# A transformer block on eight cores: where the weight loads are issued and where the small splits stand

## The chip, the cores and the metric

The kernel is one program on all 8 NeuronCores of a Trainium2 chip. Two cores share one batch row: each takes half of the queries of that row and has all its keys. No core waits for another. The metric is the device time in microseconds of the slowest core. Engines in the profile: PE is TensorE (PEld its weight loads), DVE is VectorE, ACT is ScalarE, POOL is GpSimd, SP is SyncE, which here only issues transfers. A name with q (SPq, ACTq, POOLq) is the engine's sequencer issuing a transfer.

## What is computed

The reference is a post-norm block: attention with a block-sparse mask, then a mixture of experts (64 routed experts of width 64, top 8, and 2 shared ones of width 512). Inputs are float32, x is (4, 1024, 256), and each core computes 512 of the 4096 tokens.

```python
# cut to what matters
qkv = x @ w_qkv.T + b_qkv                      # 16 heads of 16
scores = einsum('bhqd,bhkd->bhqk', q * scale, k) + mask   # own block or a block 0 mod 24
x = layernorm(x + softmax(scores) @ v @ w_out.T + b_out)
probs = softmax(x @ router_w + router_b)
tw, ti = top_k(probs, 8)                        # weights normed to 1
ffn = sum_e gate_e * (silu(x @ w1[e] + b1[e]) @ w2[e] + b2[e]) + shared experts
out = layernorm(x + ffn)
```

The FFN is applied to every token of x.

## The kernel before

Every float32 operand is split into two float16 parts, high and low (high is the rounded value, low the rest), and each product is made of three float16 matmuls. A split is an ACT instruction that writes the high part (`input_high`, L452), then a DVE instruction that reads the raw value and the high part, both in SBUF, and writes the low part (`input_low`, L618). DVE's `small_lows` does the same for the router's weights (`rwl`, L634) and for `b2` (L636). For the experts' weights POOL does both, per group of 1 MB and in four pieces: four multiplications (L429), four copies to float16 (L432), four TENSOR_TENSORs for the low part (L435).

The order of each engine is the order of its code; semaphores tie them together. The stages:

1. SP issues the five input loads (L359); ACT issues five small ones (L472 to L475: biases, router weights, `b2`, hidden biases). PE projects keys and queries for four quads of heads, ACT and DVE evict them as high and low (`qk_high`, `qk_low`).
2. The projected parts are copied inside SBUF by transfers into stacks `ks` and `qz` (96 rows of parts per quad; `stack_keys` L344, `stack_queries` L353). SP issues group 0, then the queries of groups 1 and 2, then all of group 3; POOL issues the keys of groups 1 and 2. Group 0 is the first pair of quad 0, group 1 its second, group 2 is quad 1, group 3 quads 2 and 3. The rows 96 to 127 of the stacks are set by POOL's memsets (L409, L415).
3. PE makes maxima (L983, L987) of quad 0 and 1, which DVE reduces (L655). The row maxima of quad 0 are transposed and written back as a row of `qz` by two transfers of 4 KB (L369). Only then can PE compute the scores of quad 0 (L1030), after 24 maxima by the order of the code. Projections of values fill PE in between (L889). ACT takes the exponentials (L502), PE sums the values (L1056). The next quads follow in a software pipeline. The maxima wait for POOL's setup (`pe.wait_ge(s_pool, 4)`), whose last step is the identity `ident` (L421).
4. Output projection, residual, first layer norm (DVE L731 to L743, ACT L531), router, then the 40 chunks of hidden units; chunk c needs weight group c // 4. In the FFN PE is busy nearly throughout.

POOL_GROUPS = 6 of the 10 weight groups are loaded and split by POOL (`load_group` L396, `split_group`), with two buffers `graw[0]` and `graw[1]`; group g goes to `graw[g % 2]`. Groups 6 to 9 are split by ACT and DVE during the FFN.

The last input split, of the output weights (`OUT_STEP`), stands before the change with ACT behind all value evictions, and with DVE behind the row maxima of quad 3 (`max_rows`, L669), together with `small_lows`.

Of the kernel before, what the change touches and what calls it, by code (L numbers as in the profile page):

```python
# [11 lines left out]
def post_ln_block_kernel(  # L12
# [28 lines left out]
    ALU = mybir.AluOpType  # L41
# [5 lines left out]
    Q = NT * TB  # L47
# [104 lines left out]
    with ctx:  # L152
# [50 lines left out]
        b2h, b2l = (braw[:, 2 * Q + D // 2 * r:2 * Q + D // 2 * r + D // 2].bitcast(f16) for r in range(2))  # L203
# [8 lines left out]
        rwraw, b2raw = sb("rwraw", [128, KD, E])[:, :, :], sb("b2raw", [128, D])[:, :]  # L212
# [31 lines left out]
        s_hm = sem("head_masks_set")  # L244
        s_rpick = sem("row_pick_ready")
# [4 lines left out]
        s_split = sem("ffn_weight_split_steps")  # L250
        s_late = [sem(f"last_ffn_weights_loaded{r}") for r in range(2)]
# [104 lines left out]
        def _(sp):  # L356
            for n, (is_weight, k, cols) in enumerate(INPUT_LOADS):
                dst, src = (wa, w_attn) if is_weight else (xk, x_keys)
                sp.dma_start(dst[:, k, cols], src[:, k, cols]).then_inc(s_in[n], 16)  # L359
            stack_keys(sp, 0, s_stk[0])  # L360
# [33 lines left out]
        def _(pool):  # L394
# [3 lines left out]
            def split_bias(cols, n):  # L398
# [12 lines left out]
            pool.wait_ge(s_pool, 1)  # L411
            pool.wait_ge(s_blo, 2 * 16)
            split_bias(slice(0, B_OUT), 0)
            load_group(0)
            pool.memset(qz[KROWS:128, :, :, :, :].rearrange("p q c e n -> p (q c e n)").bitcast(f32), 0.0)\  # L415
                .then_inc(s_pool, 1)
            pool.wait_ge(s_pool, 2)
            split_bias(slice(B_OUT, BW), 1)
            pool.memset(ident[:, :], 0.0).then_inc(s_pool, 1)
            pool.wait_ge(s_pool, 3)  # L420
            pool.affine_select(out=ident[:, :], in_=ident[:, :], compare_op=ALU.not_equal, fill=1.0,  # L421
                               base=0, pattern=[[-1, 128]], channel_multiplier=1).then_inc(s_pool, 1)

            def split_group(g):
                src, high, low = graw[g % 2], gh[:, g, :], gl[:, g, :]
                done = 3 * NP * g
                pool.wait_ge(s_raw[g % 2], 16 * (g // 2 + 1))
# [5 lines left out]
                for n, cols in enumerate(W_PIECES):  # L433
                    pool.wait_ge(s_split, done + NP + n + 1)
                    pool.tensor_tensor(low[:, cols], src[:, cols], high[:, cols], ALU.subtract).then_inc(s_split, 1)  # L435
                pool.wait_ge(s_split, done + 3 * NP)
                if g + 2 < NG:
                    load_group(g + 2)

            pool.wait_ge(s_pool, 4)  # L440
            for group in range(1, len(STACK_GROUPS) - 1):
                stack_keys(pool, group, s_key[group])
            load_group(1)
# [4 lines left out]
        def _(act):  # L448
# [27 lines left out]
            for step in range(VALUE_STEP + 1):  # L476
                input_high(step)
            for n in range(6):
                qk_high(n)
            for n in range(4):  # L480
                values(n)
            input_high(OUT_STEP)
            act.wait_ge(s_small, 3 * 16)
# [853 lines left out]
```

## Time and profile before

| what | us |
|---|---|
| time, median of 3 runs | 220.59 |
| the runs | 219.92 to 222.27 |
| the profiled execution's own time | 218.38 |
| its span on the slowest core (core 2) | 216.6 |
| spans of the other cores | 204.1 to 209.2 |
| PE busy on core 2 | 186.0 (86%) |
| DVE busy | 129.0 (60%) |
| ACT busy | 108.9 (50%) |
| POOL busy | 77.9 (36%) |

The time is that of the slowest core. Busy shares are averages over all stages. The views used below are: the spans of the cores; the chain, which is the work that ended last, followed back from the last instruction (start in us, length in us, what); the timeline of an engine (start, length, engine, line, operation, output<-input, shapes, count, and in brackets how long the engine had been idle and what ended that); stretches of the span with each engine's busy time and the granted TensorE clock (1.00 is 2.4 GHz, 0.50 is 1.2 GHz); and the transfers, with the microseconds from issue to landing.

### The profile page before, as it was taken

The numbers are of one execution on the slowest core, as the hardware profiler recorded it, in microseconds if no ns is written. First come the engines' busy times: TensorE is split into PE (matmuls) and PEld (weight loads), VectorE is DVE, ScalarE is ACT, GpSimd is POOL, SyncE is SP. The second block draws the span as 40 slices with busy tenths as digits, with TensorE's granted clock in tenths as the row PEclk, the third lists the DMA queues.
The fourth block names the chain that finished last, engine by engine and source line by source line (L and its number), as shares of the span: only waits on it lengthen the run. The fifth ranks groups of instructions, "written<-read, shape, count | busy, mean of one in ns | idle before, by whom it ended". The sixth has DMA issues, their size and how long they took to land.

```text
span 216.6 us, 4264 instructions; the slowest of 8 cores (204.1 to 216.6 us)
## 1 busy us (share of the span) xinstructions
PE 186.0 (86%) x1740; PEld 125.3 (58%) x1740; DVE 129.0 (60%) x254; ACT 108.9 (50%) x171; POOL 77.9 (36%) x100
## 2 busy tenths in 40 slices
PE   0399754939999469997999999999999999999990
PEld 0146533516665337585867666666666666666680
DVE  4486962947796950116475543669777844444474
ACT  0638110235767305246795745666668544444452
POOL 6299998989999999100000000000000000000000
PEclk9999996797999955599999999999999999999998
DMA  5926799952324050500000189992580800000002
GB/s 90 296 73 219 164 244 215 242 154 103 113 88 171 27 185 12 194 3 0 3 0 3 24 198 211 213 236 115 197 185 18 186 3 0 0 3 0 0 3 97
DMA packets 8155, 23.21 MB, mean 107 GB/s; under 512 B 1268, under 2 KB 2036, under 8 KB 6856
## 3 DMA queue, kind: packets, MB, share of 16 engines
q1 hardware_dynamic: 6304, 13.72, 26.9%
q0 software_dynamic: 1392, 8.98, 13.1%
q8 instruction: 14, 0.23, 0.5%
q10 hardware_dynamic: 440, 0.24, 0.4%
q14 instruction: 5, 0.04, 0.1%
HBM read 19.11 MB, written 0.66 MB: 91 GB/s over the span
## 4 chain that ended last, share of the span: by engine, by line
PE 75%; DMA 11%; DVE 8%; ACT 1%; SPq 1%; issue 1%; DVEq 0%; ACTq 0%
PE ps L889 50%; PE ps L1030 6%; PE ps L1056 5%; DMA qz<-xk 4%; PE ps L898 4%; DMA qz<-mrl 3%; DMA xk<-x_keys 3%; PE ps L983 2%; DVE rwl L634 2%; PE ps L1043 2%; DVE xk L629 1%; SPq L353 1%; PE ps L987 1%; PE ps L1195 1%; PE ps L1004 1%
## 5 line engine op out<-in xcount | busy, mean ns | idle before, releaser
L889 PE MATMUL ps<-gh,probs 128*128 128x256 f16 x320 | 54.3, 273 | 0.0
L889 PE MATMUL ps<-xh,gh 128*128 128x512 f16 (+1 forms) x172 | 47.8, 364 | 0.7 <-ACT xh L514 0.7
L545 ACT ACTIVATE wa<-ps,bcol 128x512 f32<-128x512 f32 x40 | 27.3, 686 | 34.5 <-PE ps L889 34.5
L889 PE MATMUL ps<-gl,probs 128*128 128x256 f16 x160 | 43.6, 273 | 0.0
L889 PEld LDWEIGHTS ps<-gh,probs 128*128 128x128 f16 x320 | 31.3, 98 | 11.3
L502 ACT ACTIVATE probs<-ps 128x1024 f32<-128x1024 f32 (+1 forms) x24 | 22.3, 952 | 25.5 <-PE ps L1043 14.2
L655 DVE TENSOR_REDUCE mx<-ps 128x2 f32<-128x512 f32 x32 | 20.4, 683 | 11.8 <-PE ps L983 11.7
L435 POOL TENSOR_TENSOR gl<-graw,gh 128x512 f16<-128x512 f32 x24 | 26.9, 1146 | 0.0
L889 PE MATMUL ps<-xh,gl 128*128 128x512 f16 (+1 forms) x86 | 24.3, 364 | 0.0
L889 PEld LDWEIGHTS ps<-xh,gh 128*128 128x128 f16 x172 | 16.6, 98 | 11.2 <-ACT xh L514 1.2
L775 DVE TENSOR_TENSOR probs<-xk,probs 128x512 f16<-128x512 f32 x32 | 21.9, 685 | 0.1
L556 ACT ACTIVATE probs<-xk 128x512 f16<-128x512 f32 x32 | 20.0, 624 | 2.8 <-DVE xk L770 2.8
L770 DVE TENSOR_TENSOR xk<-wa,qz 128x512 f32<-128x512 f32 x16 | 11.1, 692 | 14.4 <-ACT wa L545 14.4
L1030 PE MATMUL ps<-qz,ks 128*128 128x64 f16 (+2 forms) x176 | 16.4, 244 | 3.3 <-DMA qz<-mrl 3.3
L983 PE MATMUL ps<-ks,qz 128*128 128x256 f16 x64 | 12.4, 306 | 6.5 <-DMA qz<-xk 5.3
L889 PEld LDWEIGHTS ps<-gl,probs 128*128 128x128 f16 x160 | 15.7, 98 | 1.8
L432 POOL TENSOR_SCALAR gh<-graw 128x512 f16<-128x512 f32 x24 | 14.6, 629 | 0.0
L429 POOL TENSOR_SCALAR graw<-graw 128x512 f32<-128x512 f32 x24 | 14.1, 616 | 1.0 <-DMA graw<-w_ffn 0.9
L898 PE MATMUL ps<-xh,wah 128*128 128x512 f16 (+2 forms) x20 | 6.0, 345 | 9.0 <-ACT xh L452 9.0
L889 PEld LDWEIGHTS ps<-xh,gl 128*128 128x128 f16 x86 | 8.4, 98 | 8.9
L1030 PEld LDWEIGHTS ps<-qz,ks 128*128 128x128 f16 x176 | 10.2, 108 | 5.4 <-DMA qz<-mrl 3.5
L1056 PE MATMUL ps<-probs,vs 128*17 128x64 f32 (+2 forms) x352 | 13.3, 295 | 0.0
(155 smaller groups left out, 270.0 us busy)
## 6 DMA issues: line engine op xcount, KB each, us to landing
graw<-w_ffn POOLq DMA_DIRECT2D x8, 1024.0 KB, 5.2
qz<-gate_rows SPq DMA_DIRECT2D x8, 512.0 KB, 6.9
ks<-gate_rows SPq DMA_DIRECT2D x4, 512.0 KB, 15.1
graw<-w_ffn SPq DMA_DIRECT2D x2, 1024.0 KB, 5.5
xk<-x_keys SPq DMA_DIRECT2D x2, 512.0 KB, 8.1
qz<-xk SPq DMA_DIRECT2D x3, 256.0 KB, 10.2
wa<-w_attn SPq DMA_DIRECT2D x2, 256.0 KB, 6.7
wa<-w_attn SPq DMA_DIRECT2D x1, 512.0 KB, 10.2
```

Of the source, the lines that this page charges most:

```text
L432: pool.tensor_scalar(high[:, cols], src[:, cols], 1.0, 1.0, ALU.mult, ALU.mult).then_inc(s_split, 1)
L435: pool.tensor_tensor(low[:, cols], src[:, cols], high[:, cols], ALU.subtract).then_inc(s_split, 1)
L502: act.activation(probs[unit % 2][:, 2 * c:2 * c + 2, 0:w], ps[:, score_bank(n, 0):score_bank(n, 0) + 2, 0:w], ACT.Exp, scale=HD**-0.5 / SQ ...
L545: act.activation(hs[c % 4], ps[:, c % U_BANKS, :], ACT.Silu, bias=bcol[:, c:c + 1], scale=1.0 / (SX * SW)).then_inc(s_silu, 1)
L556: act.activation(hh[c % 4], hc[c % 4], ACT.Copy).then_inc(s_hh, 1)
L655: dve.reduce_max(dst, src, axis=AX.X).then_inc(s_free, 1)
L775: dve.tensor_tensor(hl[c % 4], hc[c % 4], hh[c % 4], ALU.subtract).then_inc(s_hl, 1)
L889: last = pe.matmul(dst, s, m, start=start and n == 0, stop=stop and n == len(terms) - 1, skip_group_check=skip)
L898: pe.matmul(ps[:, n, dst], (wah, wal)[a][:, k, col0:col0 + 128], (xh, xl)[b][:, k, tokens], start=start and k == 0 and a == b == 0, stop=F ...
L983: last = pe.matmul(ps[:, bank, 256 * (t % 2):256 * (t % 2) + 256], qz[:, q, c, e, TB * t:TB * t + TB], keys, start=True, stop=True)
L1030: last = pe.matmul(ps[:, score_bank(n, e), dst:dst + w], ks[:, q, c, TB * i:TB * i + TB], qz[:, q, c, e, src:src + w], start=q < NQ - 1 or ...
L1056: last = pe.matmul(ps[32 * g:32 * g + HD + 1, SUMS, dst:dst + w], vs[:, i, 4 * q + g, :], probs[unit % 2][:, g, src:src + w], start=u == 0 ...
```

## The change

Five things are edited.

1. SP issues the loads of weight groups 0 and 1 right behind the five input loads, on two new semaphores (`s_early`). POOL no longer issues them.
2. POOL issues the load of group 2 in the middle of group 1 (after its eight copies and multiplications), not at the end of group 0. Groups 3 and on stay at the end of the group two before.
3. On POOL, the memset of `qz`'s padding goes; DVE does it (a new semaphore `s_qzero`, on which PE waits too). `ident` is made before the bias splits, and the second bias split follows the first directly.
4. ACT makes the high parts of the output weights, router weights and `b2` before all `qk_high`, and DVE their low parts before all `qk_low`. ACT so waits for its small loads there.
5. `rwraw` and `b2raw` lie in `probs[0]`, which is free by then, and the parts of `b2` get tiles of their own, since `braw` is still in use by the bias split.

```diff
-        b2h, b2l = (braw[:, 2 * Q + D // 2 * r:2 * Q + D // 2 * r + D // 2].bitcast(f16) for r in range(2))
+        b2h, b2l = (sb(f"b2_{part}", [128, D], f16)[:, :] for part in ("high", "low"))
         mrh = braw[0:16, 2 * Q + D:2 * Q + D + TB // 2].bitcast(f16)
...
-        rwraw, b2raw = sb("rwraw", [128, KD, E])[:, :, :], sb("b2raw", [128, D])[:, :]
+        rwraw = probs[0][:, 0, 0:KD * E].rearrange("p (k e) -> p k e", k=KD)
+        b2raw = probs[0][:, 1, 0:D]
         halves = probs[1][:, :, :].rearrange("p g n -> p (g n)").bitcast(f16)
...
                 sp.dma_start(dst[:, k, cols], src[:, k, cols]).then_inc(s_in[n], 16)
+            for g in range(2):
+                sp.dma_start(graw[g][:, :], w_ffn[g, :, :]).then_inc(s_early[g], 16)
             stack_keys(sp, 0, s_stk[0])
...
             pool.wait_ge(s_pool, 1)
+            pool.memset(ident[:, :], 0.0).then_inc(s_pool, 1)
+            pool.wait_ge(s_pool, 2)
+            pool.affine_select(out=ident[:, :], in_=ident[:, :], compare_op=ALU.not_equal, fill=1.0,
+                               base=0, pattern=[[-1, 128]], channel_multiplier=1).then_inc(s_pool, 1)
+            pool.wait_ge(s_pool, 3)
             pool.wait_ge(s_blo, 2 * 16)
             split_bias(slice(0, B_OUT), 0)
-            load_group(0)
-            pool.memset(qz[KROWS:128, :, :, :, :].rearrange("p q c e n -> p (q c e n)").bitcast(f32), 0.0)\
-                .then_inc(s_pool, 1)
-            pool.wait_ge(s_pool, 2)
             split_bias(slice(B_OUT, BW), 1)
-            pool.memset(ident[:, :], 0.0).then_inc(s_pool, 1)
-            pool.wait_ge(s_pool, 3)
-            pool.affine_select(out=ident[:, :], in_=ident[:, :], compare_op=ALU.not_equal, fill=1.0,
-                               base=0, pattern=[[-1, 128]], channel_multiplier=1).then_inc(s_pool, 1)
-
             def split_group(g):
...
                 done = 3 * NP * g
-                pool.wait_ge(s_raw[g % 2], 16 * (g // 2 + 1))
+                if g < 2:
+                    pool.wait_ge(s_early[g], 16)
+                else:
+                    pool.wait_ge(s_raw[g % 2], 16 * (g // 2))
                 for cols in W_PIECES:
...
                 for n, cols in enumerate(W_PIECES):
+                    if g == 1 and n == 0:
+                        load_group(2)
                     pool.wait_ge(s_split, done + NP + n + 1)
...
                 pool.wait_ge(s_split, done + 3 * NP)
-                if g + 2 < NG:
+                if g >= 1:
                     load_group(g + 2)
-            pool.wait_ge(s_pool, 4)
+            pool.wait_ge(s_pool, 3)
             for group in range(1, len(STACK_GROUPS) - 1):
                 stack_keys(pool, group, s_key[group])
-            load_group(1)
             for g in range(POOL_GROUPS):
...
             act.dma_start(bcol[:, :], hidden_bias).then_inc(s_small, 16)
-            for step in range(VALUE_STEP + 1):
+            for step in range(OUT_STEP + 1):
                 input_high(step)
+            act.wait_ge(s_small, 3 * 16)
+            act.activation(rwh[:, :, :], rwraw, ACT.Copy, scale=SW).then_inc(s_smh, 1)
+            act.activation(b2h, b2raw, ACT.Copy, scale=SW).then_inc(s_smh, 1)
             for n in range(6):
...
                 values(n)
-            input_high(OUT_STEP)
-            act.wait_ge(s_small, 3 * 16)
-            act.activation(rwh[:, :, :], rwraw, ACT.Copy, scale=SW).then_inc(s_smh, 1)
-            act.wait_ge(s_bstep, 6)
-            act.activation(b2h, b2raw, ACT.Copy, scale=SW).then_inc(s_smh, 1)
-            act.wait_ge(s_pool, 4)
+            act.wait_ge(s_pool, 3)
             act.activation(ident_sw, ident[:, :], ACT.Copy, scale=SW).then_inc(s_isw, 1)
...
                     if g < POOL_GROUPS + 2:
-                        act.wait_ge(s_raw[g % 2], 16 * (g // 2 + 1))
+                        act.wait_ge(s_raw[g % 2], 16 * (g // 2))
                     else:
...
+            dve.memset(qz[KROWS:128, :, :, :, :].rearrange("p q c e n -> p (q c e n)").bitcast(f32), 0.0)\
+                .then_inc(s_qzero, 1)
+
             def input_low(step):
...
-            for step in range(VALUE_STEP + 1):
+            for step in range(OUT_STEP + 1):
                 input_low(step)
+            small_lows()
             for n in range(6):
...
                     max_rows(q, r)
-                    if q == NQ - 1:
-                        input_low(OUT_STEP)
-                        small_lows()
                 elif kind == "back":
...
             values_after(0)
-            pe.wait_ge(s_pool, 4)
+            pe.wait_ge(s_pool, 3)
+            pe.wait_ge(s_qzero, 1)
             for n in range(NSTEPS + 2):
```

`qz` and its padding are used as before, and the work of each instruction is unchanged. What moves on POOL, which issues and splits the weights: first the rows of the kernel before, from the first memset (`ks`'s padding) to the first group's split. `braw` and `bpair` are the biases and their parts.

```order
L409 MEMSET ks 32x4096
L400 ISA
L400 TENSOR_SCALAR braw<-braw 128x768
L402 TENSOR_SCALAR bpair<-braw 128x768
L404 TENSOR_TENSOR bpair<-braw,bpair 64x768
L396 DMA graw<-w_ffn 128x2048
L415 MEMSET qz 32x4096
L400 TENSOR_SCALAR braw<-braw 128x576
L402 TENSOR_SCALAR bpair<-braw 128x576
L404 TENSOR_TENSOR bpair<-braw,bpair 64x576
L419 MEMSET ident 128x128
L421 AFFINE_SELECT ident<-ident 128x128
```

And the same place after the change, up to the keys of groups 1 and 2.

```order
L414 MEMSET ks 32x4096
L417 MEMSET ident 128x128
L419 ISA
L419 AFFINE_SELECT ident<-ident 128x128
L405 TENSOR_SCALAR braw<-braw 128x768
L407 TENSOR_SCALAR bpair<-braw 128x768
L409 TENSOR_TENSOR bpair<-braw,bpair 64x768
L405 TENSOR_SCALAR braw<-braw 128x576
L407 TENSOR_SCALAR bpair<-braw 128x576
L409 TENSOR_TENSOR bpair<-braw,bpair 64x576
L347 DMA ks<-kh 32x1024 x2
L347 DMA ks<-kl 32x1024
```

The weight load and one memset have left, `ident` stands first, and the second bias split has nothing between it and the first.

On DVE, the rows of the kernel before around the last row maxima (L663 to L669) and the first attention outputs (L681, L683):

```order
L663 TENSOR_REDUCE ps<-ps 16x64
L667 TENSOR_SCALAR last_rows<-ps 16x128
L669 SCALAR_TENSOR_TENSOR last_rows<-ps,last_rows 16x128
L618 SCALAR_TENSOR_TENSOR wal<-wa,wah 128x2x256
L634 SCALAR_TENSOR_TENSOR rwl<-rwraw,rwh 128x128
L636 SCALAR_TENSOR_TENSOR braw<-b2raw,braw 128x256
L681 RECIPROCAL rc<-ps 128x16
L683 TENSOR_TENSOR kl<-ps,rc 128x4x64
```

And the beginning of DVE after the change, from its last small memset to the first evictions of keys (`kl`) and queries (`xk`). `b_low` and `b_high` are the parts of `b2`, `probs` now holds the raw small weights.

```order
L616 MEMSET vs 128x128
L618 MEMSET qz 32x4096
L624 SCALAR_TENSOR_TENSOR wal<-wa,wah 128x512
L624 SCALAR_TENSOR_TENSOR xl<-xk,xh 128x512 x2
L624 SCALAR_TENSOR_TENSOR wal<-wa,wah 128x512
L624 SCALAR_TENSOR_TENSOR xl<-xk,xh 128x512 x2
L624 SCALAR_TENSOR_TENSOR wal<-wa,wah 128x2x256 x2
L640 SCALAR_TENSOR_TENSOR rwl<-probs,rwh 128x128
L642 SCALAR_TENSOR_TENSOR b_low<-probs,b_high 128x256
L630 SCALAR_TENSOR_TENSOR kl<-ps,kh 128x512 x2
L635 SCALAR_TENSOR_TENSOR xk<-ps,hm,xk 128x512 x2
```

The three splits that stood between L669 and L681 are now between the input splits and the first `kl`, and the `qz` memset is ahead of all splits.

## Rows read from the trace of the kernel before

**Rows 1.** Spans of the cores: us from first to last instruction, mean granted clock

```profile
core 2: 216.6 us, clock 0.933
...
core 5: 209.2 us, clock 0.971
```

**Rows 2.** Chain that ended last, core 2: start us, us, what

```profile
39.64 7.27 DMA qz<-mrl
...
70.57 1.07 DVE wal L618
...
71.65 5.08 DVE rwl L634
...
76.73 0.33 DVE braw L636
...
77.84 1.09 PE ps L1013 x4
...
95.78 0.59 PE ps L1122 x4
```

**Rows 3.** Transfers, core 2: issues by line, count, KB each, median us to landing

```profile
qz<-mrl SPq DMA_DIRECT2D x3, 4.0 KB, 1.7
...
bcol<-hidden_bias ACTq DMA_DIRECT2D x1, 20.0 KB, 8.9
```

**Rows 4.** Stretches, core 2: engines' busy us, then PEclk, DMA share, GB/s

```profile
30.00:36.00 6.00, 0.73 (x9) 0.44 (x7) 0.92 (x2) 0.60 (x1) 5.60 (x6) 0.84 1.01 249
...
78.00:86.00 8.00, 8.00 (x85) 5.25 (x85) 1.38 (x2) 2.64 (x3) 8.00 (x12) 0.50 0.37 133
```

**Rows 5.** Timeline of POOL, core 2

```profile
25.30 0.55 POOL L396 DMA_DIRECT2D graw<-w_ffn  x1
...
72.09 4.48 POOL L435 TENSOR_TENSOR gl<-graw,gh 128x512 f16<-128x512 f32 x4
```

**Rows 6.** Tile `graw`, core 2: its ten loads of 1 MB

```profile
DMA to landing us min/median/max: 4.8/5.2/11.4
```

**Rows 7.** Chain that ended last, core 0

```profile
69.35 1.09 DVE wal L618
...
71.06 0.75 DVE braw L636
...
72.58 0.63 PE ps L1013 x4
...
84.22 0.59 PE ps L1122 x4
```

**Rows 8.** Timeline of DVE, core 0: reductions of quads 0 and 1

```profile
22.81 2.48 DVE L655 TENSOR_REDUCE mx<-ps 128x2 f32<-128x512 f32 x4 [0.26 <-PE ps L983]
...
28.29 2.48 DVE L655 TENSOR_REDUCE mx<-ps 128x2 f32<-128x512 f32 x4 [2.06 <-PE ps L983]
...
38.21 1.00 DVE L655 TENSOR_REDUCE gx<-ps 128x1 f32<-128x384 f32 x2
```

**Rows 9.** Timeline of DVE, core 5: its first reduction

```profile
27.72 2.48 DVE L655 TENSOR_REDUCE mx<-ps 128x2 f32<-128x512 f32 x4 [1.93 <-PE ps L983]
```

**Rows 10.** Chain that ended last, core 5: its first scores

```profile
49.58 1.03 PE ps L1030 x2
```

**Rows 11.** Timeline of DVE, core 2: the start

```profile
1.10 1.18 DVE L602 MEMSET braw<- 128x1344 f32 x1 [1.10 <-PEq L1323]
...
7.69 0.69 DVE L618 SCALAR_TENSOR_TENSOR wal<-wa,wah 128x512 f16<-128x512 f32 x1 [3.79 <-ACT wah L452]
```

**Rows 12.** Timeline of ACT, core 2: last input split, first key

```profile
13.33 0.63 ACT L452 ACTIVATE wah<-wa 128x512 f16<-128x512 f32 x1 [0.99 <-DMA wa<-w_attn]
...
16.28 0.60 ACT L458 ACTIVATE kh<-ps 128x512 f16<-128x512 f32 x1 [2.32 <-PE ps L914]
```

**Rows 13.** Timelines of POOL and DVE, core 0: end of the weight splits

```profile
84.11 4.49 POOL L435 TENSOR_TENSOR gl<-graw,gh 128x512 f16<-128x512 f32 x4
...
88.83 0.16 DVE L741 SCALAR_TENSOR_TENSOR nmr<-mv,rstd 128x1 f32<-128x1 f32 x1
```

More of the change, by code:

```diff
@@ L244, in post_ln_block_kernel @@
         s_hm = sem("head_masks_set")
+        s_qzero = sem("query_padding_zeroed")
         s_rpick = sem("row_pick_ready")
@@ L250, in post_ln_block_kernel @@
         s_split = sem("ffn_weight_split_steps")
+        s_early = [sem(f"first_ffn_weights_loaded{r}") for r in range(2)]
         s_late = [sem(f"last_ffn_weights_loaded{r}") for r in range(2)]
```

## The prediction

> **What bounds the kernel now.** I read the spans of the cores first [rows 1]. The time is that of the slowest core, and one core stands far above the rest: core 2 at 216.6 us, the next is core 5 at 209.2 us. So two cores have to be followed. The profiled execution took 218.38 us, 1.8 us more than its slowest span, and stands 2.2 us below the median of the runs shown.
>
> The chain of core 2 [rows 2] shows three places where TensorE (PE) waits for something the change touches. From 39.64 to 46.91 us it is a transfer, a 4 KB row of maxima (`qz<-mrl`, L369). The same transfer issued at a quiet time lands in 1.7 us by the median [rows 3]; here it stands in SyncE's queue behind the stacked keys and queries. Before it, from 30 to 36 us, the 16 DMA engines are busy at a share of 1.01 [rows 4], and weights are part of what they carry: the second group is issued at 25.30 us [rows 5], the third at the end of the first group's split, and the slowest weight load took 11.4 us to land against a median of 5.2 [rows 6]. From 70.57 us the chain runs through three small splits on VectorE (L618, L634, L636) up to 77.06 us: 6.49 us, of which `rwl` alone takes 5.08. It handles 128 columns, and on core 0 the three take 69.35 to 71.81 us, 2.5 us in all [rows 7]. What differs is GpSimd: on core 2 it starts its four TENSOR_TENSORs at 72.09 us [rows 5], they end at 76.57, and `rwl` ends 0.16 us later. A VectorE instruction that reads two tensors of SBUF waited there through four GpSimd instructions in a row. Third, after this gap the granted clock is 0.50 from 78 to 86 us [rows 4], which is the 1.2 GHz level. From the transposes of L1013 to those of L1122 core 2 needs 95.78 - 77.84 = 17.94 us, core 0 needs 84.22 - 72.58 = 11.64 us [rows 2, 7]: 6.3 us for the clock.
>
> **The change part by part.**
>
> *Weight groups 0 and 1 behind the inputs.* The loads themselves cost nothing more; 1 MB was loaded beside the bias work anyway. The second MB leaves the stretch in which the stacks are moved, and group 2 is no longer issued at the end of group 0 but in the middle of group 1, one multiplication and one copy of four pieces each later. So the row of maxima has few or no weights beside it. What is late next is VectorE. On core 0 its reductions run from 22.81 to 39.21 us with one wait of 2.06 us [rows 8]: 14.3 us of work for the 24 maxima and the first row. Core 2 can therefore start its scores at about 23.6 + 14.3 = 37.9 us instead of 46.96, core 5, whose first reduction is at 27.72 us [rows 9], at 42.0 instead of 49.58 us [rows 10]. The bounds: -9 us on core 2 and -7.6 on core 5 if nothing moves the first reduction; 0 if the stacks now come late by as much.
>
> *What that pushes at the front.* The stacks of the first quad stand behind 2 MB on the same queue. The last inputs are used at 13.33 us [rows 12]. The quickest weight load landed 4.8 us after its issue [rows 6]; without the 1.7 us of a tiny transfer [rows 3] that leaves 3.1 us for 1 MB (an estimate), so the two are in at 13.3 + 6.2 = 19.5 us. The first reduction of core 0 is at 22.81 us [rows 8], and its stacks need some 2 us to land: hidden, or 1 us late.
>
> *Ident moved ahead, `qz` padding moved to VectorE.* VectorE gets the memset before its first split: 1344 columns took 1.18 us [rows 11], so 4096 take 3.6 us, and it idles 3.79 us there. Price 0; without this cover 3.6 us of the start. PE's wait for `ident` ends earlier, which helps only where the stacks are there.
>
> *The four small splits moved to the front.* Gone at the back: 6.5 us on core 2, 2.5 us on the others. At the front ScalarE idles 2.32 us before `kh` [rows 12], and its three new instructions are no longer than three of VectorE's splits, 0.69 us for 512 columns [rows 11], so for 512 + 128 + 256 columns 1.2 us: hidden if the small loads are there. VectorE waits for the same `kh` and needs 1.2 us alone too. But its splits now meet the second bias split of GpSimd, which follows the first without the memset between. As on core 2 at 71 us, two-tensor splits can wait for GpSimd. On core 0 waiting made 1.2 us of them into 2.5 [rows 7], on core 2 into 6.5. Bounds 0 (covered) and 5.3 us (as core 2, no cover); I take 1.5 us, near core 0, since what GpSimd has there is three instructions and not a run of four TENSOR_TENSORs.
>
> *Where a stall may go.* GpSimd and VectorE now shift by different amounts. On core 0 the last GpSimd TENSOR_TENSORs run from 84.11 to 88.60 us and the first later two-tensor instruction of VectorE, `nmr` (L741), starts at 88.83 [rows 13]: it just clears. After the change GpSimd, rid of the memset and of one wait for a load, is 2 to 4 us earlier in its groups (an estimate), and VectorE reaches `nmr` about 5.5 (scores) + 2.5 (splits) + 1 (clock) = 9 us earlier. So `nmr` of one of the two halves falls into the four TENSOR_TENSORs and waits up to 4.5 us, and PE with it. I take 3 us, and 1.5 us for a lower clock after it (bounds 0 and 6.3).
>
> The Trainium skill says the same of the port (SBUF, "Who interferes with whom"): a VectorE instruction with two SBUF inputs and a GpSimd instruction that reads SBUF lock each other out for a whole instruction, and whoever comes first holds it. By that rule each wait would be at most one TENSOR_TENSOR of 1.1 us, and the stall at `nmr` would be 1 us rather than 3, the total 2 us lower; the 5.08 us of `rwl` speak against it.
>
> *Sum, core 5*: 209.2 - 7.6 + 1.5 (scores start) - 2.5 (splits) - 1 (less time at the lower clock after the scores start; it was 5 us) + 4.5 (stall at `nmr` with its clock) = 204.1. *Core 2*: 216.6 - 9.0 + 1.5 - 6.5 - 6.3 + 4.5 = 200.8. Slowest 204.1, with 1.8 around it 205.9 us against 218.38. The median stood 2.2 us above the profiled time before; I add half of it and predict 207 us.
>
> **The rivals.**
>
> *No stall at `nmr`.* VectorE gets in between two GpSimd instructions, or is past. For it: on core 0 the same three splits met GpSimd's TENSOR_SCALARs and took turns with them. Against it: core 2. Time 207 - 4.5 = 202.5 us, and 201 if the front costs nothing.
>
> *The front loses more.* The small loads of ScalarE's queue (`bcol` lands 8.9 us after its issue [rows 3]) shared the engines with the inputs; if they now come in with the weights, some 6 to 7 us later, ScalarE's first `kh` waits for them, since its wait for them stands ahead of every `kh`. For it: 8.9 us for 20 KB is long, so they did wait for inputs. Against it: they stand in a queue of their own and are issued while the inputs still move. It costs 7 - 2.3 = 4.7 us: about 212 us.
>
> *The stall moves but is not smaller.* One core again loses 5 us and has the lower clock for the 15 us behind it. The time is then 205.9 + 2 + 6.3 + 4 = 218 us, no change. This also stands for the change not doing what it says.
>
> *Slower.* The two weight loads hold back the stacks of the first quad in SyncE's queue, if that is served in order, as the wait of `qz<-mrl` behind the stacks suggests [rows 2]. Core 5's scores would have to start 12 us later than now (209.2 - 2.5 + 1.8 + x = 220.6) for a loss, which means 14.6 us for each MB ahead of them. The worst weight load took 11.4 us, at the busiest time; at 18 us each it would be 228 us. The row that excludes most of it is the median of 5.2 [rows 6].
>
> **How the numbers follow.** My forecast (stall at `nmr`, 204 to 209.5) gets 0.48; no stall (200 to 203.5) 0.24; the front loses more (209.5 to 214) 0.16; stall not smaller 0.07; slower 0.05. A measurement of this kernel tells about 1% from no change, so the first three are faster: 0.89 with a little of the fourth; within 1% 0.06; slower 0.05. The range is 200 to 214, which leaves out 0.12 above and a little below.
>
> **What would show it.** Right: on every core the wait for `qz<-mrl` before the first scores is under 2 us, and the scores start at 38 to 45 us; the splits of `wal`, `rwl`, `b2` stand before 19 us; no gap at 70 us; the granted clock is 1.00 from 50 to 85 us. The stall: an L741 row (of the new numbering) of more than 1 us that ends with GpSimd's last TENSOR_TENSOR. The front: the first `kl` no more than 2 us later than before, the first reduction of core 2 before 26 us. Wrong: if the first reductions come 4 us late or more, the order of the queue was mis-sized; if the time falls below 200 us, the stall at `nmr` and the front cost nothing and the runs' slowest core was held by more than I counted.

## The result, and the profile after

The changed kernel takes 207.09 us (median; 206.61 to 208.63), the one before 220.25 us beside it (219.56 to 222.27): a ratio of 0.94, 95% interval 0.932 to 0.948. The forecast was 207 us. The total came out by luck: three terms came out worse than forecast, one came out better, and they cancelled. The traces and the runs below show which. Executions in which one die fell behind at a lower clock, or that took over 1.5% longer than the kernel's fastest, are left out; only for before, which scatters more, medians below are over all, and by the strict rule would be 218.44 us beside the first four experiments (one execution of seven), 212.19 beside the next four (one of seven), 220.47 and 216.07 after that.

The spans of the cores, where [rows 1] has 216.6 and 209.2 us:

```profile
core 1: 201.2 us, clock 0.988
core 2: 205.5 us, clock 0.973
core 3: 205.6 us, clock 0.975
...
core 5: 205.5 us, clock 0.975
```

Core 2 is 11.1 us shorter than before, core 5 3.7 us, and the new slowest, core 3, is 1.4 us longer (204.2 before). What went is a core that stood out, not a stretch that all cores shared. Core 2 at 70 us, timeline of VectorE (start us, us, instruction, idle before it in brackets), then its stretches with the columns of [rows 4]:

```profile
70.58 0.28 DVE L676 SCALAR_TENSOR_TENSOR last_rows<-ps,last_rows 16x128 f16<-16x128 f32 x1
71.45 0.26 DVE L688 RECIPROCAL rc<-ps 128x16 f32<-128x16 f32 x1 [0.59 <-PE ps L1008]
...
73.74 0.69 DVE L697 TENSOR_SCALAR kh<-ps 128x512 f16<-128x512 f32 x1 [1.57 <-PE ps L1017]
```

```profile
30.00:36.00 6.00, 5.87 (x70) 4.28 (x67) 5.31 (x10) 0.76 (x2) 5.91 (x8) 0.94 1.07 132
...
46.00:52.00 6.00, 5.18 (x31) 3.11 (x32) 3.02 (x7) 2.60 (x3) 3.28 (x6) 0.57 0.59 244
...
78.00:86.00 8.00, 8.00 (x174) 6.09 (x171) 1.50 (x6) 3.98 (x5) 7.67 (x13) 1.00 0.36 133
```

The three small splits are gone from here, VectorE idles where `rwl` took 5.08 us [rows 2], and the clock at 78 to 86 us is 1.00, the 2.4 GHz level, instead of 0.50. The first stretch shows something else: the DMA engines are as full as before (1.07), but move 132 GB/s where it was 249 [rows 4]. Weights are no longer among it: the third group is issued only at 39.23 us. The stacks alone, copies from SBUF to SBUF, keep the engines busy.

The start of the scores is the disappointment. The first scores of PE on core 2 and on core 5 (in brackets the wait for the row of maxima), and the front of the chain of core 3:

```profile
46.82 1.03 PE L1034 MATMUL ps<-qz,ks 128*128 128x512 f16 x2 [3.99 <-DMA qz<-mrl]
```

```profile
46.22 1.03 PE L1034 MATMUL ps<-qz,ks 128*128 128x512 f16 x2 [3.27 <-DMA qz<-mrl]
```

```profile
3.13 2.81 ACTq L478
...
7.21 12.61 DMA bcol<-hidden_bias
...
20.49 0.83 DVE rwl L640
...
25.21 2.38 DMA qz<-xk
```

Core 2 starts them where it did (46.96 us in [rows 2], as 39.64 + 7.27 and the matmul behind it), core 5 3.4 us earlier [rows 10]. On core 3 the chain begins with `bcol`, 20 KB that took 12.6 us to land (8.9 on core 2 in [rows 3]; over the eight cores it is 8.0 us in the mean before and 12.1 after). ScalarE on core 3 waits for it with everything behind it, and makes its first `kh` at 20.37 us, where core 3 had it at 15.11 us before:

```profile
19.84 0.31 ACT L484 ACTIVATE rwh<-probs 128x128 f16<-128x128 f32 x1 [4.01 <-DMA bcol<-hidden_bias]
20.06 0.40 ACT L485 ACTIVATE b_high<-probs 128x256 f16<-128x256 f32 x1
20.37 1.07 ACT L463 ACTIVATE kh<-ps 128x512 f16<-128x512 f32 x2
```

And the stall that I had put at `nmr` did not come. On core 1 GpSimd's last run of TENSOR_TENSORs ends at 84.78 us and `nmr` starts at 84.79; on core 2 they end at 88.16 and it starts at 89.32:

```profile
80.29 4.49 POOL L441 TENSOR_TENSOR gl<-graw,gh 128x512 f16<-128x512 f32 x4
```

```profile
84.79 0.16 DVE L745 SCALAR_TENSOR_TENSOR nmr<-mv,rstd 128x1 f32<-128x1 f32 x1
```

From the start of `nmr` to the end of the program both kernels need 116.2 us on cores 2 and 5, so the whole gain lies ahead of it.

### The profile page after: what moved, and what is told of

The parts are those of the page before. It is cut to its first block, busy times and chain, and to the rows that moved or that the text cites. A ratio compares the mean times of both kernels' runs of the same rounds, so it can differ in the third digit from the quotient of the medians.

```text
span 205.6 us, 4266 instructions; the slowest of 8 cores (201.2 to 205.6 us)
## 1 busy us (share of the span) xinstructions
PE 179.6 (87%) x1740; PEld 120.7 (59%) x1740; DVE 127.6 (62%) x255; ACT 108.2 (53%) x171; POOL 73.2 (36%) x97
## 4 chain that ended last, share of the span: by engine, by line
PE 75%; DMA 11%; DVE 8%; ACTq 2%; issue 1%; ACT 1%; DVEq 0%
PE ps L893 54%; DMA bcol<-hidden_bias 6%; PE ps L1034 6%; PE ps L1060 5%; DMA qz<-mrl 3%; PE ps L987 3%; DVE mx L662 3%; PE ps L1047 2%; PE ps L991 1%; ACTq L478 1%; DMA qz<-xk 1%; DVE kl L630 1%; PE ps L1008 1%; PE ps L1200 1%; DVE xk L635 1%
## 5 line engine op out<-in xcount | busy, mean ns | idle before, releaser
L893 PE MATMUL ps<-xh,gl 128*128 128x512 f16 (+1 forms) x86 | 24.3, 364 | 0.0
L774 DVE TENSOR_TENSOR xk<-wa,qz 128x512 f32<-128x512 f32 x16 | 11.1, 692 | 14.4 <-ACT wa L548 14.4
L1034 PE MATMUL ps<-qz,ks 128*128 128x64 f16 (+2 forms) x176 | 14.9, 230 | 3.4 <-DMA qz<-mrl 3.4
L987 PE MATMUL ps<-ks,qz 128*128 128x256 f16 x64 | 12.9, 308 | 4.3 <-DMA qz<-xk 3.8
L436 POOL TENSOR_SCALAR gh<-graw 128x512 f16<-128x512 f32 x24 | 14.1, 609 | 0.0
L774 DVE TENSOR_TENSOR xk<-wa,ps 128x512 f32<-128x512 f32 x8 | 5.5, 689 | 11.9 <-PE ps L1200 11.9
L1034 PEld LDWEIGHTS ps<-qz,ks 128*128 128x128 f16 x176 | 9.2, 101 | 5.4 <-DMA qz<-mrl 3.6
## 6 DMA issues: line engine op xcount, KB each, us to landing
wa<-w_attn SPq DMA_DIRECT2D x1, 512.0 KB, 12.1
```

Of the source, the lines that this page charges most:

```text
L436: pool.tensor_scalar(high[:, cols], src[:, cols], 1.0, 1.0, ALU.mult, ALU.mult).then_inc(s_split, 1)
L774: dve.tensor_tensor(hc[c % 4], hs[c % 4], gates, ALU.mult).then_inc(s_hc, 1)
L893: last = pe.matmul(dst, s, m, start=start and n == 0, stop=stop and n == len(terms) - 1, skip_group_check=skip)
L987: last = pe.matmul(ps[:, bank, 256 * (t % 2):256 * (t % 2) + 256], qz[:, q, c, e, TB * t:TB * t + TB], keys, start=True, stop=True)
L1034: last = pe.matmul(ps[:, score_bank(n, e), dst:dst + w], ks[:, q, c, TB * i:TB * i + TB], qz[:, q, c, e, src:src + w], start=q < NQ - 1 or ...
```

## The experiments

The edits are shown shortened. Times are medians of the timed runs; before had medians of 218.2 to 221.6 us beside these runs, single runs 212.2 to 227.9. "Splits only", "all but the splits", "before, turns" and "small splits late" ran on one chip, the two with the loads and the two with the row on ACT's queue on a second, the last four on a third; the changed kernel was repeated on the third alone, so its distance to the variants on the other two is not a direct comparison. The other columns are means over the eight cores of each kernel's profiled execution, read from its timelines: the first reduction (DVE), the first scores (PE), and the time from the last row's split (`last_rows`) to `nmr`.

| kernel | us (range) | first reduction | first scores | last row to nmr |
|---|---|---|---|---|
| before | 220.25 | 24.3 | 46.1 | 19.7 to 20.2; core 2 30.45 |
| after | 207.09 (206.6 to 208.6) | 27.0 | 44.7 | 19.05 |
| splits only | 212.17 (210.2 to 212.9) | 25.1 | 47.7 | 19.05 |
| all but the splits | 205.34 (204.3 to 206.5) | 24.9 | 41.9 | 19.7 to 20.2; core 7 22.7 |
| before, turns | 211.9 (210.0 to 213.2) | 25.3 | 48.6 | 19.3 to 24.1 |
| small splits late | 205.06 (204.2 to 206.9) | 24.7 | 42.5 | 19.05 |
| loads by POOL | 210.0 (209.6 to 211.4) | 25.9 | 47.1 | 19.05 |
| third load late | 212.55 (212.4 to 213.7) | 26.6 | 44.0 | 19.05 |
| row on ACT's queue | 205.37 (204.4 to 206.2) | 24.7 | 43.9 | 19.05 |
| the same, turns | 207.53 (206.9 to 208.5) | 25.0 | 42.8 | 19.05 |
| queries behind row | 208.3 (208.2 to 208.6) | 24.8 | 39.4 | 19.05 |
| stacks behind row | 217.6 (216.0 to 218.9) | 24.8 | 39.0 | 19.05 |
| splits in the row's wait | 206.1 (205.4 to 207.0) | 24.9 | 42.1 | 19.05 |
| after, again | 207.06 (205.4 to 207.2) | 26.8 | 44.2 | 19.05 |

**One part alone: the early splits.**

```
 kernel before, ScalarE and VectorE:
-for step in range(VALUE_STEP + 1): ...   qk ...   values ...
-input(OUT_STEP); rwh / rwl; b2h / b2l           # VectorE's: behind the last row
+for step in range(OUT_STEP + 1): ...
+rwh / rwl; b2h / b2l                            # ahead of qk and values
```

> The kernel before with one part of the change alone: the splits of the output and small weights stand early on ScalarE and VectorE (with the tiles they need); loads, POOL and query padding as before. Theory A (the gain is the trio at 70 us and the low clock behind it; the early loads bring nothing): all of the gain, 205 to 208 us; no core has a VectorE operation of over 1 us at 68 to 76 us, the clock there is 1.00. Theory B (as predicted: the loads carry some 7 us of the slowest core's gain by an earlier scores start): 211 to 214 us. In both the wait for the small loads is under 1 us, as bcol lands 9 and not 12.6 us after its issue.

Theory B in the time: 212.17 us. That is 9.4 us under the median of its own before (221.61), 6.3 under the strict 218.44. The first scores stay late (47.7 us, waiting 6.3 us for `qz<-mrl` in the mean), so what this run leaves out, the early loads with the padding and `ident`, carries the rest. The experiment on the loads further down bears on which.

**All but that part.**

```
 changed kernel: the reverse of the edit above
```

> The changed kernel with the splits of the output and small weights back behind the last row step; early loads, third group in mid-group and padding on VectorE stay. Theory A: the time goes back to 212 to 219 us, with the three operations taking 2.5 us on a core where no POOL TENSOR_TENSOR runs meanwhile and 5 to 7 us on one where four of them do. Rival (it was a matter of POOL's phase alone, which the early loads shift by 3 us): without a collision the three cost 2.5 us, 209 to 210 us. The wait for the small loads before the first kh is gone, and first kh comes at 15 to 16 us.

Theory A fell, and so did the rival's price, though not its mechanism: 205.34 us, with all the gain and more, though the splits are back at their old place. The stall needs VectorE's splits to fall on GpSimd's run of four, and either part of the change moves them apart: this one because everything comes earlier by different amounts, the one above because the splits are elsewhere. So their gains do not add. Without the wait for `bcol` the first reduction comes 2.1 us earlier than after and the scores start 2.9 us earlier; the splits at the back cost 1.1 us in the mean (20.2 against 19.05), 0.8 without core 7. They are not free of GpSimd either. Core 7 of this run, VectorE and GpSimd:

```profile
61.89 2.17 DVE L625 SCALAR_TENSOR_TENSOR wal<-wa,wah 128x512 f16<-128x512 f32 x1
63.98 0.69 DVE L641 SCALAR_TENSOR_TENSOR rwl<-rwraw,rwh 128x128 f16<-128x128 f32 x1
```

```profile
59.00 4.51 POOL L440 TENSOR_TENSOR gl<-graw,gh 128x512 f16<-128x512 f32 x4
```

`wal` lasts until 64.06 us, the run of four until 63.51. The splits of the other seven cores met no such run in this execution, and took 0.7 to 1.2 us each.

**The stall by itself, in the kernel before.**

```
 split_group, kernel before:
 for n, cols in enumerate(W_PIECES):
-    pool.wait_ge(s_split, done + n + 1)
+    pool.wait_ge(s_split, done + NP + 2 * n)
     pool.tensor_scalar(high[:, cols], ...)
-for n, cols in enumerate(W_PIECES):
-    pool.wait_ge(s_split, done + NP + n + 1)
+    pool.wait_ge(s_split, done + NP + 2 * n + 1)
     pool.tensor_tensor(low[:, cols], ...)
```

> The kernel before with POOL's split of a weight group in another order: after the four scalings, TENSOR_SCALAR and TENSOR_TENSOR take turns piece by piece, where four of the one and then four of the other stood; same operations, same number. Theory (a VectorE operation such as rwl waits for as long as POOL's TENSOR_TENSORs follow one another without a gap): no operation at L634 lasts over 1.8 us, the 5.08 us stall is gone, and the slowest core has 211 to 215 us of span, 213 to 216 us in all. Rival (it waits for any POOL work, or the stall is not POOL's doing): L634 still takes 4 to 5 us on the core that meets it, and the time stays at 220 us.

211.9 us against 218.44 (212.55 against 221.61 if every execution of both is taken), with nothing moved but the order of GpSimd's work: no instruction of the three splits lasts over 2.6 us. So 6.5 to 9 us of the time before was this one meeting on whichever core hit it, although the first scores come 2.5 us later here. It is not the limit of 1.8 us that I expected: on cores 3 and 7 `rwl` took 2.58 us beside GpSimd's four TENSOR_SCALARs.

**The front: the wait for the small loads.**

```
 changed kernel, ScalarE:
 for step in range(OUT_STEP + 1): input_high(step)
-wait small loads; rwh; b2h
 for n in range(6): qk_high(n)
+wait small loads; rwh; b2h
 for n in range(4): values(n)
 (VectorE: small_lows() behind the six qk_low)
```

> The changed kernel with only the small weights' splits (router, output bias) moved from ahead of the projections' evictions to behind them, on ScalarE and VectorE; the output weights' split stays early. Theory F (the wait of 3.2 to 4.1 us for bcol holds back the keys, their stacks and the scores): first kh 3 us earlier, at 15 to 17 us, first reduction at 25 to 26 us, scores start at 43 to 44 us, 204 to 205 us in all. Rival D (the DMA engines are full until the stacks are in, and the first row's transfer queues behind them): the first kh comes earlier but the scores still start at 46 to 47 us, and the time is 206 to 208 us.

Theory F. `bcol` still takes 13.1 us on core 3, but nobody waits; the first `kh` stands at 15.65 us there, not 20.37:

```profile
14.51 1.15 ACT L457 ACTIVATE wah<-wa 128x512 f16<-128x512 f32 x2 [3.04 <-DMA wa<-w_attn]
15.65 0.60 ACT L463 ACTIVATE kh<-ps 128x512 f16<-128x512 f32 x1
```

First reduction and first scores each come 2.3 us earlier in the mean, and the time is 205.06 us. The two weight loads that stand ahead of the stacks in SyncE's queue are hardly felt: 24.7 us for the first reduction, 24.3 before. With ScalarE's wait gone, what VectorE does at the front comes to light, in the chain of core 3:

```profile
4.81 3.47 DVE qz L618
...
15.18 2.75 DVE wal L624 x2
...
17.93 1.20 DVE kl L630 x2
```

The padding of `qz` lasts until 8.28 us, and the first split starts at 8.31 us where it started at 7.29 us before. The last two pieces of `wal` take 2.75 us and not 1.4 as two of 0.69 [rows 11], beside GpSimd's second bias split, and `kl` waits for them although `kh` is there at 15.65 us.

**The loads back on GpSimd, and the third load late.**

```
 loads by POOL: -sp: groups 0 and 1 behind the inputs
                +pool: group 0 between the bias splits, group 1 behind its key stacks
 third load late: -load_group(2) ahead of group 1's first TENSOR_TENSOR
                  +load_group(2) at the end of group 1
```

> The changed kernel with the first two weight groups loaded where the kernel before has them (by POOL: group 0 between the two bias splits, group 1 behind POOL's key stacks); early splits, padding on VectorE and the third group in mid-group stay. Theory L (the two early loads free the DMA engines for the stacks, which shortens the wait for the first row's transfer from 6 to 3 us, and are what delays bcol): bcol lands about 9 us after its issue, the wait before the first kh is under 1.5 us, the first reduction comes at 24 to 26 us, but the wait for qz<-mrl is 5 us and more and the scores start at 46 to 49 us: 209 to 212 us. Rival (the load's place does not matter, the padding's and POOL's order does): 205 to 208 us.

> The changed kernel with the third weight group loaded at the end of group 1's work on POOL and not in its middle. POOL then waits longer for its third group (1 to 2 us, 3.5 already on one core) and all its later TENSOR_TENSORs come some 4 us later. Theory S (VectorE's nmr waits behind a gapless row of POOL TENSOR_TENSORs, which in the changed kernel end just ahead of it): nmr takes 2 to 4.5 us on most cores, and the time is 209 to 212 us. Rival: nmr stays at 0.16 us whatever POOL does, 207 us.

The first: theory L in the time (210.0 us), in `bcol` (6.7 to 9.2 us) and in the start of the scores (47.1 us), though not in the wait named: it shows in part at the stacks, as 4.08 us for `qz<-xk` before 25.36 us on core 4, with two more waits of 1.3 and 1.5 us behind, and only 1.7 us in the mean before the scores. The second: theory S. `nmr`, one column wide, took 2.4 to 4.1 us on six of the eight cores. Core 6, VectorE and GpSimd:

```profile
87.69 4.14 DVE L745 SCALAR_TENSOR_TENSOR nmr<-mv,rstd 128x1 f32<-128x1 f32 x1
```

```profile
87.34 4.48 POOL L439 TENSOR_TENSOR gl<-graw,gh 128x512 f16<-128x512 f32 x4
```

The run of four ends at 91.82 us and `nmr` at 91.83. The clock falls behind it, where the changed kernel has 1.00 on the same core:

```profile
92.00:96.00 4.00, 2.82 (x13) 1.90 (x14) 2.55 (x9) 1.78 (x4) 0.61 (x1) 0.57 0.67 207
96.00:100.00 4.00, 4.00 (x23) 3.16 (x22) 1.42 (x3) 2.06 (x3) 0.00 (x0) 0.58 0.16 59
```

So my stall was real; the changed kernel misses it, by 0.01 us on core 1, because its third load is early.

**The first row's transfer.**

```
 row on ACT's queue (on top of "small splits late"):
-sp:  wait s_free; dma_start(qz[KROWS + j, 0], part)     # quad 0, mrh and mrl
+act: the same, ahead of the first exponential
```

> As the run with the small weights' splits behind the projections' evictions, and besides the first row's two transfers (mrh and mrl of quad 0) are issued on ScalarE's DMA queue, which is empty by then, and not on SP's behind the last stacks. Theory Q (they wait for their turn in SP's queue): the mrl transfer takes 2 to 3 us and not 7, the wait before the scores falls from 3.3 to 5.2 us to under 1.5 us, scores start at 40 to 42 us, 201 to 203 us in all. Rival B (the DMA engines themselves are full, and any queue waits as long): mrl takes 5 us and more, 204.5 to 206 us.

Rival B, by the transfer itself: issued on an empty queue, `mrl` takes 4.7 to 7.2 us on the eight cores, 6.06 on core 2, and not 2 to 3. The time is that of the run without it, 205.4 us. Chain of core 2, and its stretches:

```profile
38.26 6.06 DMA qz<-mrl
```

```profile
28.00:32.00 4.00, 2.71 (x30) 1.89 (x31) 2.41 (x5) 0.00 (x0) 4.00 (x5) 1.00 1.06 162
32.00:36.00 4.00, 3.44 (x36) 2.02 (x33) 3.93 (x10) 0.60 (x1) 3.91 (x7) 1.00 1.04 141
36.00:40.00 4.00, 2.91 (x28) 1.54 (x26) 4.00 (x8) 1.11 (x4) 3.97 (x7) 1.00 1.10 146
```

The engines are full of stacks at 141 to 162 GB/s. But the run does not show that the queue is worth nothing. The mean over the cores is 5.7 us, on SyncE's queue in "small splits late" it is 7.2. And ScalarE issues the row late: on core 2 VectorE has it ready at 35.09 us, and ScalarE issues its first part only at 37.64 (in "small splits late" SyncE did so at 34.79, 0.03 us after it was ready), since its last eviction of values stands ahead of it and waits for PE:

```profile
37.63 0.60 ACT L471 ACTIVATE vs<-ps 128x512 f32<-128x512 f32 x1 [4.61 <-PE ps L897]
37.64 0.58 ACTq L499 DMA_DIRECT2D qz<-braw  x1
```

What the queue saved, some 1.5 us, the late issue took back and more: the scores start at 43.9 us, 42.5 without it. No run here has both the empty queue and the early issue. The Trainium skill (DMA: Bandwidth & Descriptors, "Queues, rings and completion order") says that each engine takes turns between queues packet by packet. That some of the wait went with the queue fits it; that 4.7 us and more are left, against 1.7 at a quiet time [rows 3], shows that a turn of its own is not enough to pass quickly here.

```
 SP, on top of "small splits late":
 stacks of groups 0, 1, 2
-stack_keys(3); stack_queries(3)
 row of quad 0
+stack_queries(3)                    # queries behind row
+stack_keys(3); stack_queries(3)     # stacks behind row
```

> As the run with the small weights' splits behind the projections' evictions (205.06 us), and SP issues the query stacks of quads 2 and 3 (three transfers of 256 KB, issued at 29.9 us there) behind the first row's two transfers and not ahead of them. Theory B (the first row's 4 KB take 7 us because the DMA engines are full of stacks, in whatever queue): mrl takes 4 to 5 us, scores start at 39 to 41 us, and the time is 202 to 204 us if the late stacks are in before quad 2's maxima, some 8 us behind the start. Rival (the third weight group's 1 MB, issued at 38 us, fills the engines as well, or the late stacks hold back quad 2): mrl 6 us and more or a new wait for qz<-xk at 45 to 50 us, 205 us or more.

> As the run before this one, with the key stacks of quads 2 and 3 (3 x 256 KB more) behind the first row's transfers too. Theory B: mrl takes 2 to 3 us, the scores start at 37 to 39 us, and no clock of 0.50 behind them; then quad 2's maxima wait 0 to 4 us for their stacks, which land 10 to 13 us after the row: 201 to 204 us. Rival: the stacks' wait takes all of it back, 205 us or more, with a wait of 4 us and more for ks or qz at 44 to 50 us.

The wait for the row is gone (0.1 us in the mean, scores at 39 us), and the time is worse than without the edit, 208.3 and 217.6 us (ratios to before 0.944, 0.938 to 0.951, and 0.989, 0.978 to 1.000). The rivals hold. PE of core 0 in the one and in the other:

```profile
47.83 0.61 PE L988 MATMUL ps<-ks,qz 128*128 128x256 f16 x2 [7.33 <-DMA qz<-xk]
```

```profile
56.15 0.61 PE L988 MATMUL ps<-ks,qz 128*128 128x256 f16 x2 [14.96 <-DMA qz<-xk]
```

The stacks that were put behind the row (0.75 MB in the one, 1.5 MB in the other) have to pass before quad 2; whoever lets the row ahead pays at its maxima. The third weight group's 1 MB, issued at 38.45 us on core 0 of the first, runs beside them; how much of the wait is its doing, no run separates.

**GpSimd's turns in the changed kernel, and the splits in the row's wait.** On top of "row on ACT's queue" the edit of the stall's experiment; and, on the changed kernel alone, all moved splits put where VectorE waits for the first row:

```
 VectorE, ring loop:  +if r == ring_step.index(1): input_low(OUT_STEP); small_lows()
 ScalarE:             +wait s_sml >= 2 ahead of the first exponential
```

> As the run before this one in the list, and POOL's TENSOR_SCALARs and TENSOR_TENSORs of a weight group take turns besides. Theory (stalls of VectorE behind POOL's rows of TENSOR_TENSORs still lengthen some core in some executions of the changed kernel): 1 us less than that run and a smaller spread. Rival (POOL's turns cost VectorE and POOL more waits than they save): equal or 1 us more. No VectorE operation on a 128 x 128 tile over 1.8 us.

> The changed kernel with all the split work that it moved (output weights' low part, rwl, b2l, and their high parts) taken off the front again, but not put back at 70 us: on VectorE it stands in the 3 to 5 us in which VectorE has nothing to do because the scores wait for the first row's transfer; ScalarE's parts stand behind the projections' evictions. ScalarE's first exponential waits for it. Theory (front of e4, back of the changed kernel): scores start at 40.5 to 44.5 us as in e4, last row to nmr 19.05 us as in the changed kernel and not 19.8, 203.5 to 205 us, 2 to 3 us under the changed kernel. Rival (POOL's TENSOR_TENSORs of group 1, which run at 39 to 44 us, stall the moved operations past the row's arrival): an operation of over 3 us there, scores' maxima late, 206 us or more.

> The changed kernel as it is, on the same chip as the run before this one, for a comparison of the two. Expected 206.5 to 207.5 us; cores whose first kh comes after 19 us have their first reduction after 28 us and end last.

Turns cost 2.2 us between the medians here (205.37 to 207.53), although `nmr` comes 0.7 us earlier in the mean. They stretch GpSimd's work (its last TENSOR_TENSOR ends near 91 us on core 3, not 85.8), and on that core, the slowest, they meet `nmr` for 1.03 us. That is the 0.7 us by which the two profiled executions differ; where the rest of the 2.2 us lies, the traces do not show. The splits in the row's wait start the scores at 42.1 us, but run into group 1's TENSOR_TENSORs. Core 0, VectorE and GpSimd:

```profile
40.45 5.00 DVE L626 SCALAR_TENSOR_TENSOR wal<-wa,wah 128x512 f16<-128x512 f32 x1
45.36 0.28 DVE L642 SCALAR_TENSOR_TENSOR rwl<-probs,rwh 128x128 f16<-128x128 f32 x1
```

```profile
40.40 4.48 POOL L441 TENSOR_TENSOR gl<-graw,gh 128x512 f16<-128x512 f32 x4
```

The first exponential waits for them, at 45.5 us in the mean where all-but-the-splits has 42.8. The ratio to before is 0.953 (0.942 to 0.964), that of the changed kernel on the same chip 0.956 (0.948 to 0.963): nothing gained. The rival was right. The changed kernel itself repeats its time, 207.06 us, and its slowest core (6, 205.4 us) is again one with a late first `kh` (20.26 us) and first reduction (29.5 us). That this holds for every core with a late `kh` was too much: core 3 of that run has its `kh` at 19.77 us, its reduction at 27.67 and a span of 203.3.

## Why the prediction came out, step by step

The sum by stretches, each term as forecast and as measured (us; a stretch is from one event to the next):

| stretch | core 5 forecast | core 5 measured | core 2 forecast | core 2 measured |
|---|---|---|---|---|
| start to first scores | -6.1 | -3.4 | -7.5 | -0.1 |
| first scores to last row | -1.0 | +0.8 | 0 | +0.5 |
| last row to `nmr` | -2.5 | -1.1 | -12.8 | -11.4 |
| `nmr` to end | +4.5 | 0.0 | +4.5 | 0.0 |
| span | 204.1 | 205.5 | 200.8 | 205.5 |

On core 5 three terms together came out 5.9 us too hopeful and the stall 4.5 us too grim. The slowest core was 1.5 us longer than forecast (205.6, core 3), and the 1.1 us added for the median were not needed: the median lies 0.3 us below the profiled execution. That is why 207 stands beside 207.09. On core 2 nothing cancelled: it ends 4.7 us later than forecast, which does not show in the time only because cores 3 and 5 are as long.

- *The stall and the low clock on core 2* (-6.5 and -6.3 us): right in mechanism and nearly in size. From `last_rows` to `nmr` core 2 went from 30.45 to 19.05 us, 11.4 of the 12.8 us. On the other cores the term of -2.5 us measured 1.1 (core 5: 20.16 to 19.05), so the three splits' 2.5 us had not been in PE's way in full; what they lay beside was not looked at. Moving the splits was not the only way to this gain: "all but the splits" has no such stall either, though one of its cores loses 2.9 us there.
- *The scores start 9.0 and 7.6 us earlier, less 1.5 for the front*: failed. Measured 0.1 on core 2, 3.4 on core 5, 1.4 in the mean. The 14.3 us of reductions, from which these terms were made, hold within 0.4 us: on core 2 28.53 + 14.3 + 3.99 us of wait is 46.82, on core 5 28.28 + 14.3 + 3.27 is 45.85 against 46.22. What failed are the two things at its ends. The rival "the front loses more" happened: `bcol` landed 4.1 us later in the mean and held back the first reduction by 2.7 us in the mean (4.9 on core 2); with that wait moved off, 2.3 us of the start come back. And PE still waits 3.2 us for the row of maxima (6.2 before), not under 2: "few or no weights beside it" was true, and the 132 GB/s of stacks at a share of 1.07 filled the engines alone. I had read the 1.01 of [rows 4] as the weights' doing. SyncE's queue, which I also blamed, is the smaller part: off it the transfer took 5.7 us and not 7.2.
- *The priced cost of the split's place at the front* (1.5 us, for meeting GpSimd): real, but hidden behind a larger wait. What cost was ScalarE's wait for the small loads, 2.6 to 4.4 us on seven cores, which I had only as a rival of 0.16. With it moved off, two pieces of `wal` stand in the chain of core 3 for 1.4 us more than alone. The sign that the splits stand before 19 us failed with it: `rwl` starts at 20.49 us on core 3.
- *The stall at `nmr`* (+4.5 us): failed, 0.91 us at most on core 0, 0.16 on most. The mechanism is real (the late third load brings it back, 212.6 us); the phase was wrong. I let VectorE come 9 us earlier against 2 to 4 of GpSimd; in the mean of the seven cores without the stall VectorE reached `nmr` 2.8 us earlier (89.7 to 86.9), since the scores gained so little, and GpSimd's last run began 2.9 us earlier (84.8 to 81.9), within the 2 to 4 that I had. Both moved by the same, and it cleared as before.
- *Less time at the lower clock behind the scores' start* (-1 us on core 5): failed, +0.8. Core 5 computes its scores from 46.22 us at a clock of 0.50 until 52 us, 5.8 us; before it began at 49.58 and the clock rose during the microsecond from 53 to 54, after some 4 us. Core 5 after, and before:

```profile
46.00:52.00 6.00, 5.78 (x31) 3.33 (x32) 3.49 (x8) 3.07 (x3) 4.00 (x7) 0.50 0.64 224
```

```profile
52.00:58.00 6.00, 6.00 (x80) 3.92 (x82) 4.84 (x10) 3.97 (x5) 5.97 (x11) 0.87 0.51 178
```

- *The two weight loads ahead of the stacks* (0 or 1 us): right, 0.4 us in the mean in "small splits late", padding included.
- So the rivals on the good and the bad side came true together, and the prices that they had were near: 202.5 + 4.7 = 207.2 us. The signs I named showed it: waits of 0.9 to 4.0 us for `qz<-mrl`, scores at 42.6 to 46.8 us, core 2's first reduction at 28.5 us and not before 26.
- *The padding on VectorE and `ident` ahead* (price 0): nearly. In "small splits late", which has both, the first `kh` comes at 16.5 us in the mean, 16.1 before; VectorE's first split starts up to 1 us later than before, as on core 3.
- The 14.6 us for each MB in the rival "Slower" is not worked out there. From its own terms (scores 12.1 us later than 49.58, less 14.3 of reductions, 2 for the stacks and the last input at 13.33) it is 16.0 us. Nothing hangs on it: nothing of the kind happened.

The best versions measured leave the small weights' splits behind the projections' evictions (205.06 us) or all the splits where they were (205.34 us). They ran on another chip than the repeat of the changed kernel, which had 207.09 us the first time and 207.06 the second; that they are about 1% faster rests on ranges that touch (204.2 to 206.9 against 205.4 to 208.6), not on a direct comparison.

## What to carry to other kernels

A VectorE instruction that reads two tensors of SBUF can last as long as a gapless run of GpSimd's TENSOR_TENSORs that it meets (4 to 5 us for the runs of four here), however small it is: look where such runs fall before and after every move, on every core, since a shift of 3 us decides it. When a small load's consumer is moved ahead of the critical engine's work, its landing time under the new traffic is the price, not its instructions. And a small transfer that meets full DMA engines gains little from a queue of its own (1.5 of 7.2 us here), and that only if the other engine is free to issue it. A place further ahead removed its wait here, and the bytes that it overtook made a longer wait elsewhere.

## What the hardware showed that I had not expected

- The same meeting of VectorE and GpSimd has several outcomes: `rwl` takes 0.28 us alone, 0.69 us beside TENSOR_SCALARs in "all but the splits", 2.58 us beside a run of them, and to the end of the run beside TENSOR_TENSORs, within 0.6 us (5.08 us; `wal` 5.00, `nmr` 4.14 us). The Trainium skill (SBUF — State Buffer, "Who interferes with whom") calls the shared port an exclusive lock; the rows agree, and beside TENSOR_TENSORs VectorE did not get it between two GpSimd instructions of a run.
- The stacks, copies from SBUF to SBUF in this kernel's shapes, fill the 16 DMA engines at 132 to 162 GB/s (share 1.04 to 1.10), while weights from memory move at 244 GB/s with a share of 0.59.
- A one-column instruction (`nmr`) can hold its whole core for 4 us, and PE's clock is 0.57 for some us behind it.
